# One expert ahead: a new order of TensorE's work in a mixture of experts, with six input buffers instead of four

## The diff under test

There are six buffers for the loads instead of four. TensorE's order becomes up(e + 1), transposes(e + 2), down(e). ScalarE and VectorE follow: the gating of expert e + 1 and the copies of expert e + 2 stand ahead of the scaling of expert e, and `sg` has two buffers. The body of the new `gate` functions is the old code. `transposes`, `up`, `down` and GpSimd's code stay as they are.

```diff
-    XB, YB = 4, 4
+    XB, YB = 6, 4
...
-        th, sg, h = st.sb("th", [HE, 2, CAP]), st.sb("sg", [HE, CAP]), st.sb("h", [HE, 2, CAP])
+        th, sg, h = st.sb("th", [HE, 2, CAP]), st.sb("sg", [HE, 2, CAP]), st.sb("h", [HE, 2, CAP])
...
+            t_copy(0)
+            gate(0)
+            t_copy(1)
             for e in range(E1):
                 if e + 1 < E1:
-                    t_copy(e + 1)
+                    gate(e + 1)
+                if e + 2 < E1:
+                    t_copy(e + 2)
...
             transposes(0)
+            up(0)
+            transposes(1)
             for e in range(E1):
-                up(e)
                 if e + 1 < E1:
-                    transposes(e + 1)
+                    up(e + 1)
+                if e + 2 < E1:
+                    transposes(e + 2)
                 down(e)
```

More of the change, by code:

```diff
@@ L1828, in t_copy, with gate @@
                 nc.scalar.copy(xT[:, e % 2, :, 0:P], pt[0][:, :, :]).then_inc(t_out[0], 1)
-            t_copy(0)
-            for e in range(E1):
+            def gate(e):
                 act.wait_ge(S["up_done"], e + 1)
@@ L1834, in _ @@
                 nc.scalar.activation(th[:, e % 2, :], pu[e % 2][0:HE, :], ACT.Tanh, scale=0.5).then_inc(S["th_done"], 1)
+            t_copy(0)
+            gate(0)
+            t_copy(1)
+            for e in range(E1):
                 if e + 1 < E1:
-                    t_copy(e + 1)
+                    gate(e + 1)
+                if e + 2 < E1:
+                    t_copy(e + 2)
                 act.wait_ge(S["d_done"], e + 1)
@@ L1847, in t_copy, with gate @@
                 nc.vector.tensor_copy(xT[:, e % 2, :, P:2 * P], pt[1][:, :, :]).then_inc(t_out[1], 1)
-            t_copy(0)
-            for e in range(E1):
+            def gate(e):
                 dve.wait_ge(S["th_done"], e + 1)
                 wait(dve, S["d_done"], e - 1)
-                nc.vector.scalar_tensor_tensor(sg[:, :], th[:, e % 2, :], 1.0, pu[e % 2][0:HE, :], ALU.add, ALU.mult).then_inc(S["sg_done"], 1)
+                nc.vector.scalar_tensor_tensor(sg[:, e % 2, :], th[:, e % 2, :], 1.0, pu[e % 2][0:HE, :], ALU.add, ALU.mult).then_inc(S["sg_done"], 1)
                 dve.wait_ge(S["sg_done"], e + 1)
-                nc.vector.tensor_tensor(h[:, e % 2, :], sg[:, :], pu[e % 2][HE:2 * HE, :], ALU.mult).then_inc(S["h_done"], 1)
+                nc.vector.tensor_tensor(h[:, e % 2, :], sg[:, e % 2, :], pu[e % 2][HE:2 * HE, :], ALU.mult).then_inc(S["h_done"], 1)
+            t_copy(0)
+            gate(0)
+            t_copy(1)
+            for e in range(E1):
                 if e + 1 < E1:
-                    t_copy(e + 1)
+                    gate(e + 1)
+                if e + 2 < E1:
+                    t_copy(e + 2)
                 wait(dve, added[e % YB], 16 * ST * (e // YB))
```

## The computation

```python
E, H, CAP, C = 64, 64, 256, 512
up = jnp.einsum('ecd,edh->ech', x_disp, w_up)        # first product
g_r, v_r = jnp.split(up, 2, axis=-1)
h_r = jax.nn.silu(g_r) * v_r
out_r = jnp.einsum('ech,ehd->ecd', h_r, w_down)      # second product
y_ts = out_r[flat_e, pos_c]
y_ts = jnp.where(valid[:, None], y_ts, 0.0)
routed = (y_ts.reshape(N, TOPK, C) * w[:, :, None]).sum(axis=1)
```

## The kernel as it stood

| quantity | value |
|---|---|
| median of 3 runs (lowest to highest) | 2722.2 us (2715.99 to 2727.69) |
| profiled execution, its span | 2722.75 us, 2721.0 us |
| first transpose of the experts, last group of indirect additions | 2324.47 us, 2672.09 us |
| merge of the two sums, issued | 2675.86 us |
| TensorE busy, 2340 to 2660 us | 36.0 of 40 us in most stretches |
| granted clock of TensorE there | 1.00 of full speed |

### One profiled run, no edit

One profiled execution on the slowest core, in us unless ns is written; L12 is line 12 of the kernel. 1 busy time (PEld: TensorE's weight loads), 2 busy tenths in 40 slices (PEclk: granted clock), 3 DMA queues, 4 the chain that ended last, 5 costly groups with the idle time before them and its releaser, 6 DMA issues. The chain is left out here.

```text
span 2721.0 us, 39113 instructions
## 1 busy us (share of the span) xinstructions
PE 2319.6 (85%) x10664; PEld 1091.7 (40%) x10664; DVE 1840.5 (68%) x4036; ACT 1197.4 (44%) x1683; POOL 1245.7 (46%) x1754
## 2 busy tenths in 40 slices
PE   5898997588888958999999999999999994798991
PEld 5666665244444422233333333333333231455551
DVE  7899998666666647677777777777777733344441
ACT  5332542244444423655555555555555571233330
POOL 2777772244444432324545544344455334455552
PEclk9999998799999977999999999999999996899996
DMA  6433534797000055556556555665455311999997
GB/s 250 134 102 104 155 100 182 210 293 235 0 0 0 0 91 98 110 105 153 151 150 170 148 128 137 156 137 129 115 128 125 71 58 49 238 285 283 286 266 143
DMA packets 255895, 386.03 MB, mean 142 GB/s; under 512 B 36707, under 2 KB 144739, under 8 KB 253712
## 3 DMA queue, kind: packets, MB, share of 16 engines
q1 hardware_dynamic: 205520, 276.78, 38.1%
q0 software_dynamic: 50240, 107.80, 16.4%
HBM read 215.49 MB, written 202.10 MB: 153 GB/s over the span
## 5 line engine op out<-in xcount | busy, mean ns | idle before, releaser
L1404 DVE TENSOR_REDUCE att_mx<-att_pm 128x1 f32<-128x512 f32 x1024 | 652.0, 683 | 299.9 <-PE att_pm L1699 283.2
L1566 ACT ACTIVATE att_pT<-att_pex 128x1024 f32<-128x1024 f32 x512 | 524.5, 1027 | 466.1 <-PE att_pex L1731 464.9
L1699 PE MATMUL att_pm<-att_ks,att_qs 96*128 96x512 bf16 x1024 | 404.8, 396 | 66.2 <-DVE att_mx L1404 38.4
L1731 PE MATMUL att_pex<-att_qs,att_ks 99*128 99x512 bf16 x1024 | 384.0, 382 | 3.3 <-DMA att_qs<-att_mrow 1.8
L448 PE MATMUL ssm_y<-arena 128*128 128x288 f32 x1280 | 326.4, 413 | 37.8 <-DVEq L497 11.1
L448 PEld LDWEIGHTS ssm_y<-arena 128*128 128x128 f32 x1280 | 241.3, 192 | 122.7 <-POOL arena L391 27.6
L1433 POOL TENSOR_TENSOR att_pad<-att_zero 128x1 f32<-128x1 f32 x128 | 25.4, 198 | 564.0 <-ACT att_on L1516 362.5
L1715 PE MATMUL att_pav<-att_pT,att_va 128*32 128x512 f32 x2048 | 275.4, 610 | 3.0 <-ACT att_pT L1566 1.4
L1699 PEld LDWEIGHTS att_pm<-att_ks,att_qs 96*128 96x128 bf16 x1024 | 99.4, 97 | 417.2 <-DVE att_mx L1404 353.4
L1490 POOL DMA_INDIRECT slot_rows<-att_xr,att_target x192 | 188.7, 983 | 63.6 <-issue 63.6
L891 ACT ACTIVATE ffn_th<-ffn_pg,ffn_cc 128x512 f32<-128x512 f32 x128 | 87.9, 687 | 245.4 <-PE ffn_pv L947 245.4
(11 more groups left out here) (254 smaller groups left out, 3857.9 us busy)
## 6 DMA issues: line engine op xcount, KB each, us to landing
slot_rows<-ffn_blank SPq DMA_DIRECT2D x8, 4616.0 KB, 47.3
moe_xg<-slot_rows SPq DMA_DIRECT2D x64, 577.0 KB, 10.8
qk_parts<-att_prt SPq DMA_DIRECT2D x64, 384.0 KB, 2.5
att_qs<-qk_parts SPq DMA_DIRECT2D x192, 128.0 KB, 4.6
att_ks<-qk_parts SPq DMA_DIRECT2D x192, 128.0 KB, 7.2
ssm_wf<-in_L_ffn_w_gv SPq DMA_DIRECT2D x16, 1024.0 KB, 7.0
weighted<-att_on POOLq DMA_DIRECT2D x64, 256.0 KB, 2.7
moe_wu<-in_L_ffn_w_up SPq DMA_DIRECT2D x64, 256.0 KB, 6.1
```

The source lines that it names most:

```text
L1404: nc.vector.tensor_reduce(mx[:, c:c + 1], pm[c % 2][:, :], AX.X, ALU.max).then_inc(S["mx_out"], 1)
L1566: nc.scalar.activation(pT[:, u % 2, 2 * pair:2 * pair + 2, :], pex[pair][:, :, :], ACT.Exp, scale=SCALE).then_inc(S["ex_out"], 1)
L1699: nc.tensor.matmul(pm[c % 2][:, :], qs[0:KS, s, j, q * P:(q + 1) * P], ks[0:KS, s, j, :], start=True, stop=True).then_inc(S["mx_mm"], 1)
L1731: mm = nc.tensor.matmul(pex[pair][:, k, :], ks[0:KS + PARTS, s, head, (u % 4) * P:(u % 4 + 1) * P], qs[0:KS + PARTS, s, head, :], start=Tr ...
```

## Measured

Slower: a run takes 0.73% more time than it did.

The changed kernel takes 2743.5 us (median of 8 executions, 2729.2 to 2748.0); the kernel before takes 2720.9 us beside it (8 executions, 2716.0 to 2729.5). The ratio is 1.0073, with a 95% interval of 1.0058 to 1.0088: slower by about 20 us, where 14 us less were forecast. The profiled execution took 2729.2 us, the shortest of the eight, so the trace shows the loss smaller than it usually is: from the first load of rows to the issue of the merge, the experts' stage takes 2682.28 - 2316.66 = 365.6 us in it, against 2675.86 - 2320.64 = 355.2 us before.

What follows compares the result with a forecast made beforehand. TensorE was taken to set the experts' stage's pace narrowly, with DMA almost as full; 0.21 x 62 = 13 us plus about 1 us from the absorbed hiccup gave 2722 - 14 = 2708 us, range 2690 to 2721 us.

Steps and rivals of the forecast that it cites:

- What the change was to remove: Experts' stage, TensorE: its 0.50 us wait for h per expert goes, 5.28 to 4.78 us, 31 us in all by arithmetic alone.
- That DMA would take a part of it back: Experts' stage: nearly full DMA engines return part as waits, leaving about 5.07 us per expert, a gain of 13 us.
- That more buffers would only help: Loads in the experts' stage: six buffers absorb a 1.05 us hiccup and start loads ahead, without bandwidth; about 1 us gained.
- The rival: Experts' stage: more loads in flight delay additions, 0.1 us per expert, 6 us, 2728 us; slower by over 0.5% had chance 0.05.

## Afterwards

### Why the prediction was wrong

**What the change was to remove.** The prediction said that TensorE's 0.50 us of waiting for h would go from each expert and that 4.78 us would be left. It went, and 4.71 us were left. With 26% of the DMA bytes taken away (no new weights after the first buffers are filled) the new order took 2696.5 us and the old one 2721.4 us, so the mechanism on TensorE is real and is worth 25 us where DMA lets it be.

**That DMA would take a part of it back.** Named, and mis-sized. The prediction read a DMA share of 1.10 at 283 GB/s as almost full and still gave the change two fifths of the gain, a pace of 5.07 us that was chosen between two bounds and not worked out. With all loads in place, the new order was faster than the old one with neither number of buffers: at four it took 12 us more, at six 2743.5 us against 2740.2, a difference within the noise. With six buffers, and at most two experts' loads in flight, the new order moved 276 GB/s and the old one 277, and both took about 2728 us; the wait of TensorE for h (18.8 us of 240, of 23.1 us in all) had only become one for loads (23.4 us). So DMA took back all of the gain: this term should have left 0 us, not 14.

**That more buffers would only help.** This step failed outright, and it is the main cause of the loss: it said that six buffers absorb a hiccup and let loads start ahead. The loads do start ahead, and that costs. With six buffers alone, in the old order, the kernel took 2740.2 us, 18 us more than the kernel before; with the changed order too it took 2743.5 us. At an unchanged share of 1.10, the rate fell from 284 to 260 GB/s with six buffers alone and to 270 in the changed kernel, rows took 14.6 and 13.9 us to land instead of 10.8, and additions to `out` 8.8 and 8.4 us instead of 7.2. When at most two experts' loads were let in flight, the kernels with six buffers took only 4 us (new order) and 5 us (old order) more than the kernel before, differences that cannot be told from none. Four buffers had been more than storage: SyncE waited for a free one for 123 of 240 us, and this wait kept the queue short. With six it waited 16 us in the changed kernel and stood in the issues of loads for nearly all of the stretch.

**The rival.** The prediction did name this way to the other side, more loads in flight that delay the additions, but priced it at 6 us, as 0.1 us per expert, without a row behind the 0.1. It came to about 20 us, or 0.3 us per expert. The additions were delayed as it said, but TensorE never waited for an addition: all of its 26 us of waiting were for loads, and it was the loads' packets that took longer. A falling rate at the same share of the DMA engines stood in no term of the prediction, and no row of the kernel before, which has one depth of the queue only, could have priced it.

**Why not the order alone?** The new order with four buffers took 2734.2 us, 12 us over the kernel before. There the queue is not deep (rows land after 7.0 us, additions after 7.2): the rows are needed one expert earlier while the buffers come free no earlier, and TensorE waits 29 us of 240 for loads. Each part costs by itself, and together they cost less than the sum, 20 us against 12 + 18. With six buffers the old order loses as much as the new one, so the buffers make the loss of this change and the order adds nothing to it that could be measured. Why the losses do not add up was not tested.

**The clock.** A smaller term that was not forecast: after a wait of 2.11 us a first product took 3.55 us instead of 1.99, and from 2350 to 2590 us the mean granted clock was 0.96 of full speed, against 1.00 before. The first products of all 64 experts took 135.3 us instead of 129.3. No run separates these 6 us from the waits that bring them. The clock does not start the loss, though: with six buffers alone, TensorE ran at full clock and waited for no load from 2350 to 2450 us, 90.6 us busy of 100 as before the change, and the DMA engines already moved 262 GB/s instead of 285.

**What stays open.** The limit on the loads in flight did two things at once: it made the queue shorter, and it ended the pattern in which the additions of two experts go out back to back and GpSimd then waits over 4 us. Which of them costs the rate was not separated. It is the loads' packets that slow down, from 47.4 us of engine time per MB to 53.6 in the changed kernel and 57.6 with six buffers alone, while the additions' stay between 86 and 89. The Trainium skill, "DMA: Bandwidth & Descriptors", section "Queues, rings and completion order", says that each DMA engine takes the queues in turn, a packet at a time. The landing of the additions agrees with that where loads are taken away: 5.9 us with fewer loads against 7.2 before. Why it rises to 8.8 us with six buffers, when the loads' queue already held a backlog with four, and why the total rate falls, taking turns does not explain by itself, and it was not shown.

### What to carry to other kernels

- Read what the DMA engines do in the stage before moving work on the engine that looks like the limit. Here, at a share of 1.10 and 284 GB/s, with rows that landed after two experts' time, a 10% faster TensorE gained nothing. Taking away 26% of the bytes turned the same change from a loss of 20 us into a gain of 25 us. The share alone does not tell the two cases apart: with fewer bytes it was still 1.05 while TensorE waited for no load.
- A small number of buffers can be a throttle that a second stream lives on. When it is raised, bound the transfers in flight by a wait on an earlier landing, and look at what the other queue's landing time does. Here the bound took back most of what six buffers had cost and left no gain over four.
- Test buffers and order apart. Here both were losses when taken singly, 12 us and 18 us, and the 20 us of the whole change show neither.

### What the runs showed of the hardware

- The DMA engines' rate at a given share is not a constant. For the same mix of loads and accumulating indirect DMAs and the same share of 1.10, it was 284, 277, 276, 270 and 260 GB/s in five kernels that differ in the number of buffers, the limit on loads in flight and TensorE's order. In the old order alone it was 284 with four buffers, 260 with six, and 277 with six and at most two experts' loads in flight. With 26% fewer bytes it was 211 and 232 GB/s at shares of 1.03 and 1.05.
- Issuing a load from SyncE took 0.5 us in the median in the kernel before, with one issue of 135 over 4 us, and 1.3 us in the changed one, with 20 of 127 over 4 us and 6.5 us at most. The same loads took at most 0.9 us each to issue in the new order with four buffers. The issuing engine is held in the issue, and the profile shows this as SyncE's own time in the chain of waits (4% of the span), not as a wait.
- The Trainium skill, "DMA: Bandwidth & Descriptors", section "Issuing engines are not separate DMA queues", says that transfers started by different engines run on the same 16 DMA engines and interleave. The runs agree: taking 384 KB of loads per expert from SyncE's queue shortened the landing of GpSimd's additions from 7.2 to 5.9 us in the old order, though nothing of GpSimd's was changed.
